# A 12-layer decoder kernel with its sixteen layer norms rewritten: statistics and scaling batch by batch instead of whole-tile passes

## The edit

The sum, the centring pass, the square on ScalarE, the second sum and the scaling pass are replaced. VectorE runs one `bn_stats` per batch (32 instructions of 128 columns; each gives mean and sum of squared deviations of even and odd elements), small operations join the halves to mean and variance, ScalarE takes the root, VectorE refines its reciprocal by the same two Newton steps in 8 instructions instead of 10. Then each batch is scaled by an instruction of its own that takes mean and reciprocal root as per-partition scalars. Without coefficients, VectorE does the batches of groups 0 to 4 (20 instructions) and ScalarE those of groups 5 to 7 (12), as `rec * x + shift`. With coefficients, VectorE does all, in two instructions a batch (64). TensorE starts on a group when that group is ready, the order of groups alternates between the two engines' (0, 5, 1, 6, 2, 7, 3, 4), ScalarE copies out the first five groups in that order and VectorE the last three.

```diff
--- before.py
+++ after.py
@@ -112,15 +112,21 @@
 def norm_stage(nc, m, name, transposed=True, src=None, affine=None):
 
     src = m.x if src is None else src
+    OWN = (5, 6, 7) if affine is None else ()
+    TURN = (0, 5, 1, 6, 2, 7, 3, 4) if affine is None else tuple(range(NG))
+    ACT_KEEPS = 5
     with Stage(nc, name) as st:
-        stat = st.sb("stat", [128, 4, NB])
-        sq = st.sb("sq", [128, NB, D])
+        pair = st.sb("pair", [128, NB, 6])
+        stat = st.sb("stat", [128, 5, NB])
         chain = Chain(st.sem("dve_order"))
-        centred, squared = st.sem("centred"), st.sem("squared")
-        var_ready, std_ready = st.sem("var_ready"), st.sem("std_ready")
-        normed, turned, copied = st.sem("normed"), st.sem("turned"), st.sem("copied")
+        var_ready, std_ready, scaled = st.sem("var_ready"), st.sem("std_ready"), st.sem("scaled")
+        normed, act_normed = st.sem("normed"), st.sem("act_normed")
+        turned, copied = st.sem("turned"), st.sem("copied")
         loaded = st.sem("loaded")
         coef = st.sb("coef", [128, 2, D]) if affine else None
+        V, A_ = nc.vector, nc.scalar
+        mean, var, root, rec, shift = (stat[:, i, :] for i in range(5))
+        even, odd = pair[:, :, 0:3], pair[:, :, 3:6]
         with nc.Block() as block:
             if affine:
                 @block.sync
@@ -130,62 +136,77 @@
 
             @block.vector
             def _(dve):
-                chain(dve, nc.vector.tensor_reduce(stat[:, 0, :], src[:], AX.X, ALU.add))
-                chain(dve, nc.vector.tensor_scalar(stat[:, 1, :], stat[:, 0, :], 1.0 / D, None, ALU.mult))
-                nc.vector.tensor_tensor(m.xn[:], src[:], over(stat[:, 1, :].unsqueeze(2), 128, NB, D),
-                                        ALU.subtract).then_inc(centred, 1)
-                dve.wait_ge(squared, 1)
-                chain(dve, nc.vector.tensor_reduce(stat[:, 2, :], sq[:], AX.X, ALU.add))
-                nc.vector.tensor_scalar(stat[:, 3, :], stat[:, 2, :], 1.0 / D, LN_EPS, ALU.mult,
-                                        ALU.add).then_inc(var_ready, 1)
+                for b in range(NB):
+                    ins = V.bn_stats(pair[:, b, :], src[:, b, :])
+                chain(dve, ins)
+                chain(dve, V.tensor_tensor(shift, even[:, :, 1], odd[:, :, 1], ALU.subtract))
+                chain(dve, V.tensor_tensor(shift, shift, shift, ALU.mult))
+                chain(dve, V.tensor_tensor(var, even[:, :, 2], odd[:, :, 2], ALU.add))
+                chain(dve, V.tensor_scalar(var, var, 1.0 / D, LN_EPS, ALU.mult, ALU.add))
+                V.scalar_tensor_tensor(out=var, in0=shift, scalar=0.25, in1=var, op0=ALU.mult, op1=ALU.add).then_inc(var_ready, 1)
+                chain(dve, V.tensor_tensor(mean, even[:, :, 1], odd[:, :, 1], ALU.add))
+                chain(dve, V.tensor_scalar(mean, mean, 0.5, None, ALU.mult))
                 dve.wait_ge(std_ready, 1)
-                chain(dve, nc.vector.reciprocal(stat[:, 1, :], stat[:, 0, :]))
-
-                chain(dve, nc.vector.tensor_tensor(stat[:, 2, :], stat[:, 3, :], stat[:, 1, :], ALU.mult))
-                chain(dve, nc.vector.tensor_tensor(stat[:, 2, :], stat[:, 2, :], stat[:, 1, :], ALU.mult))
-                chain(dve, nc.vector.tensor_scalar(stat[:, 2, :], stat[:, 2, :], -0.5, 0.5, ALU.mult, ALU.add))
-                chain(dve, nc.vector.tensor_tensor(stat[:, 2, :], stat[:, 2, :], stat[:, 1, :], ALU.mult))
-                chain(dve, nc.vector.tensor_tensor(stat[:, 1, :], stat[:, 2, :], stat[:, 1, :], ALU.add))
-
-                chain(dve, nc.vector.tensor_tensor(stat[:, 2, :], stat[:, 3, :], stat[:, 1, :], ALU.mult))
-                chain(dve, nc.vector.tensor_tensor(stat[:, 2, :], stat[:, 2, :], stat[:, 1, :], ALU.mult))
-                chain(dve, nc.vector.tensor_scalar(stat[:, 2, :], stat[:, 2, :], -0.5, 0.5, ALU.mult, ALU.add))
-                chain(dve, nc.vector.tensor_tensor(stat[:, 2, :], stat[:, 2, :], stat[:, 1, :], ALU.mult))
-                chain(dve, nc.vector.tensor_tensor(stat[:, 1, :], stat[:, 2, :], stat[:, 1, :], ALU.add))
-                ins = nc.vector.tensor_tensor(m.xn[:], m.xn[:], over(stat[:, 1, :].unsqueeze(2), 128, NB, D), ALU.mult)
+                chain(dve, V.reciprocal(rec, root))
+                for k in range(2):
+                    chain(dve, V.scalar_tensor_tensor(out=root, in0=var, scalar=-0.5, in1=rec, op0=ALU.mult, op1=ALU.mult))
+                    chain(dve, V.tensor_tensor(root, root, rec, ALU.mult))
+                    chain(dve, V.tensor_scalar(root, root, 0.5, None, ALU.add))
+                    chain(dve, V.scalar_tensor_tensor(out=rec, in0=root, scalar=1.0, in1=rec, op0=ALU.add, op1=ALU.mult))
                 if affine:
                     dve.wait_ge(loaded, 32)
-                    chain(dve, ins)
-                    chain(dve, nc.vector.tensor_tensor(m.xn[:], m.xn[:], over(coef[:, 0:1, :], 128, NB, D), ALU.mult))
-                    ins = nc.vector.tensor_tensor(m.xn[:], m.xn[:], over(coef[:, 1:2, :], 128, NB, D), ALU.add)
-                ins.then_inc(normed, 1)
+                else:
+                    V.scalar_tensor_tensor(out=shift, in0=mean, scalar=-1.0, in1=rec, op0=ALU.mult, op1=ALU.mult).then_inc(scaled, 1)
+                for g in range(NG):
+                    if g in OWN:
+                        continue
+                    for b in range(GB * g, GB * g + GB):
+                        if affine:
+                            V.scalar_tensor_tensor(out=m.xn[:, b, :], in0=src[:, b, :], scalar=mean[:, b:b + 1], in1=coef[:, 0, :],
+                                                   op0=ALU.subtract, op1=ALU.mult).then_inc(scaled, 1)
+                        else:
+                            ins = V.tensor_scalar(m.xn[:, b, :], src[:, b, :], mean[:, b:b + 1], rec[:, b:b + 1],
+                                                  ALU.subtract, ALU.mult)
+                    if affine:
+                        for b in range(GB * g, GB * g + GB):
+                            dve.wait_ge(scaled, b + 1)
+                            ins = V.scalar_tensor_tensor(out=m.xn[:, b, :], in0=m.xn[:, b, :], scalar=rec[:, b:b + 1],
+                                                         in1=coef[:, 1, :], op0=ALU.mult, op1=ALU.add)
+                    ins.then_inc(normed, 1)
+                dve.wait_ge(normed, NG - len(OWN))
                 if transposed:
-                    for g in range(1, NG, 2):
-                        dve.wait_ge(turned, g + 1)
-                        ins = nc.vector.tensor_copy(m.xt[:, g * GT:(g + 1) * GT], m.ps[:, g, :])
-                    ins.then_inc(copied, 1)
-                    dve.wait_ge(copied, 2)
-                else:
-                    dve.wait_ge(normed, 1)
+                    for i in range(ACT_KEEPS, NG):
+                        g = TURN[i]
+                        dve.wait_ge(turned, i + 1)
+                        V.tensor_copy(m.xt[:, g * GT:(g + 1) * GT], m.ps[:, g, :]).then_inc(copied, 1)
+                    dve.wait_ge(copied, NG)
 
             @block.scalar
             def _(act):
-                act.wait_ge(centred, 1)
-                nc.scalar.activation(sq[:], m.xn[:], ACT.Square).then_inc(squared, 1)
                 act.wait_ge(var_ready, 1)
-                nc.scalar.activation(stat[:, 0, :], stat[:, 3, :], ACT.Sqrt).then_inc(std_ready, 1)
+                A_.activation(root, var, ACT.Sqrt).then_inc(std_ready, 1)
+                if OWN:
+                    act.wait_ge(scaled, 1)
+                    for g in OWN:
+                        for b in range(GB * g, GB * g + GB):
+                            ins = A_.activation(m.xn[:, b, :], src[:, b, :], ACT.Identity, bias=shift[:, b:b + 1], scale=rec[:, b:b + 1])
+                        ins.then_inc(act_normed, 1)
+                    act.wait_ge(act_normed, len(OWN))
                 if transposed:
-                    for g in range(0, NG, 2):
-                        act.wait_ge(turned, g + 1)
-                        ins = nc.scalar.copy(m.xt[:, g * GT:(g + 1) * GT], m.ps[:, g, :])
-                    ins.then_inc(copied, 1)
-                    act.wait_ge(copied, 2)
+                    for i in range(ACT_KEEPS):
+                        g = TURN[i]
+                        act.wait_ge(turned, i + 1)
+                        A_.copy(m.xt[:, g * GT:(g + 1) * GT], m.ps[:, g, :]).then_inc(copied, 1)
+                    act.wait_ge(copied, NG)
 
             @block.tensor
             def _(pe):
                 if transposed:
-                    pe.wait_ge(normed, 1)
-                    for g in range(NG):
+                    for g in TURN:
+                        if g in OWN:
+                            pe.wait_ge(act_normed, OWN.index(g) + 1)
+                        else:
+                            pe.wait_ge(normed, g + 1)
                         for j in range(GB):
```

## The computation

```python
def _layernorm(x, axis=-1, eps=1e-05):
    m = jnp.mean(x, axis=axis, keepdims=True)
    v = jnp.var(x, axis=axis, keepdims=True)
    return (x - m) / jnp.sqrt(v + eps)

# inside L3_xattn; L3_ffn has two of the same kind (ln1, ln2)
h = _layernorm(f_diff, ln_g, ln_b)          # (x - mu) * rsqrt(var + eps) * g + b
mlp = gelu(h @ W1.T + b1) @ W2.T + b2
return _layernorm(mlp + f_diff, ln_g, ln_b)

x = x + _L0_attn_ref(_layernorm(x), ...)
x = x + _L0_xattn_ref(_layernorm(x), ctx, ctx)
x = x + _L0_ffn_ref(_layernorm(x), ...)
...                                          # L1, L2: attn, xattn, ffn
x = x + _L3_attn_ref(_layernorm(x), ...)
x = x + _L3_xattn_ref(_layernorm(x), ctx, ctx, ...)
x = x + _L3_ffn_ref(_layernorm(x), ...)
```

## Baseline

| | us |
|---|---|
| time, median of 3 runs | 6462.08 (6459.07 to 6464.8) |
| the profiled execution: its own time | 6466.82 |
| the profiled execution: span | 6464.9 |
| busy: PE / PEld / DVE / ACT / POOL | 4719.2 / 3688.6 / 3564.7 / 1978.5 / 878.3 |
| mean granted TensorE clock | 0.821 of full speed |

### Its profile

How to read it: one execution, slowest core, us unless ns; L and a number is a source line. 1 busy time by engine, 2 the same in 40 slices (tenths; PEclk the granted TensorE clock), 3 DMA queues, 4 the chain that set the end, 5 groups by cost and what they waited for, 6 DMA issues and landing times. The chain is left out here.

```text
span 6464.9 us, 81822 instructions
## 1 busy us (share of the span) xinstructions
PE 4719.2 (73%) x31704; PEld 3688.6 (57%) x31704; DVE 3564.7 (55%) x5763; ACT 1978.5 (31%) x4096; POOL 878.3 (14%) x493
## 2 busy tenths in 40 slices
PE   4612239999999999969977487785475945489858
PEld 2301237877788877856656355554364734356648
DVE  3386635565555655544443588886623563444454
ACT  1010113333333333323432455562032021233304
POOL 0000010000000000003213111110074410022203
PEclk6556669999999999969987798996597975799969
DMA  1000022111111111110001111110121000000011
GB/s 31 0 4 0 0 78 51 35 45 45 40 37 44 45 41 43 36 44 10 1 8 59 43 46 40 46 52 8 53 37 32 1 1 2 5 3 1 2 47 37
DMA packets 276132, 186.22 MB, mean 29 GB/s; under 512 B 213459, under 2 KB 245984, under 8 KB 266419
## 3 DMA queue, kind: packets, MB, share of 16 engines
q1 hardware_dynamic: 259730, 162.96, 8.8%
q0 software_dynamic: 16032, 18.17, 1.5%
HBM read 144.45 MB, written 36.63 MB: 28 GB/s over the span
## 5 line engine op out<-in xcount | busy, mean ns | idle before, releaser
L765 PE MATMUL banks<-x_norm_t,l1a_taps 128*128 128x128 f32 (+3 forms) x4096 | 544.3, 289 | 50.6 <-POOL l1a_taps L733 50.6
L765 PEld LDWEIGHTS banks<-x_norm_t,l1a_taps 128*128 128x128 f32 x4096 | 497.6, 199 | 105.2 <-POOL l1a_taps L733 51.0
L2380 PEld LDWEIGHTS banks<-l2a_state,ident 128*128 128x128 f32 x2048 | 274.8, 214 | 224.7 <-DVE l2a_state L2543 206.0
L2380 PE MATMUL banks<-l2a_state,ident 128*128 128x128 f32 x2048 | 291.0, 302 | 153.5 <-DVE l2a_state L2543 153.5
L190 PE MATMUL banks<-ident,x_norm 128*128 128x128 f32 x352 | 62.7, 361 | 425.7 <-DVE x_norm L155 249.4
L2534 DVE TENSOR_TENSOR_SCAN l2a_state<-l2a_decay,banks 128x1024 f32<-128x1024 f32 x128 | 292.2, 2283 | 71.1 <-PE banks L2369 69.2
L2464 ACT ACTIVATE l2a_decay<-l2a_dt,l2a_rate 128x127 f32<-128x127 f32 x1024 | 304.9, 388 | 21.5 <-DVE l2a_state L2534 21.2
L190 PEld LDWEIGHTS banks<-ident,x_norm 128*128 128x128 f32 x352 | 60.1, 195 | 428.3 <-DVE x_norm L155 251.3
L743 POOL TENSOR_TENSOR l1a_v<-l1a_v,l1a_k_root 128x1024 f32<-128x1024 f32 x32 | 60.8, 1900 | 1764.7 <-ACT l1a_k_root L978 1764.7
L926 ACT ACTIVATE x_norm<-banks 128x512 f32<-128x512 f32 x128 | 76.4, 597 | 676.8 <-PE banks L765 676.8
L1080 DVE TENSOR_TENSOR l1a_ctmp<-l1a_cy,l1a_ca 128x126 f32<-128x126 f32 (+22 forms) x992 | 253.4, 255 | 54.1 <-DMA l1a_ca<-l1a_blocks 21.6
(11 more groups left out here) (747 smaller groups left out, 11064.1 us busy)
## 6 DMA issues: line engine op xcount, KB each, us to landing
l1a_decay<-l1a_decay_rows SPq DMA_DIRECT2D x32, 1024.0 KB, 4.6
x_norm<-l2a_c_rows SPq DMA_DIRECT2D x32, 1024.0 KB, 4.6
l1a_ca<-l1a_blocks SPq DMA_DIRECT2D x64, 256.0 KB, 3.9
l1a_solved<-l1a_cy SPq DMA_DIRECT2D x64, 128.0 KB, 2.6
l1a_yb<-l1a_solved SPq DMA_DIRECT2D x32, 256.0 KB, 3.3
l1a_taps<-L_attn_conv_rows SPq DMA_DIRECT2D x4, 1536.0 KB
l1a_blocks<-ctx_tok SPq DMA_DIRECT2D x64, 64.0 KB, 1.9
l1a_blocks<-ctx_feat SPq DMA_DIRECT2D x64, 64.0 KB, 1.9
```

What stands on the lines that cost most here:

```text
L765: ins = E_.matmul(out[:, c * T + late:(c + 1) * T], taps[:, 3 - late, w], m.xt[:, b * T:(b + 1) * T - late], start=(late == 0), stop=(late ...
L2380: ins = E_.matmul(ps[:, 4 + c, j * T:(j + 1) * T], m.ident[:], state[h % RING][:, k * T:(k + 1) * T], start=(half == 0 and k == 0), stop=( ...
```

## A guess before measuring

The prediction took a serial VectorE chain, with ScalarE's square between, to bound each norm stage between barriers. Savings of 42 + 102 + 6 + 33 = 183 us gave 6280 us, range 6250 to 6350.

## Measured

New time over old: 0.9723, so faster.

The changed kernel takes 6277.74 us (median of 4 runs, 6272.35 to 6292.45) against 6460.57 us for the kernel before on the same chip: a ratio of 0.9723, 95% interval 0.9702 to 0.9743, 182.8 us less (the time before is now the median of four runs). The profiled execution was the longest of the four (its own time 6292.45 us), so its span stands above the median.

The account below looks back on a forecast made before the run.

Parts of the forecast that it names:

- each norm's time counts in full: Each layer norm stands alone between two barriers, so its time is added to the span in full; 183 us saved in all.
- independent short instructions overlap: Norm stages: independent VectorE instructions overlap, 0.21 us a statistics instruction; if they merely don't, about 95 us are saved.
- the stated main doubt: Price of one short instruction in the norms; without overlap and with stalls, 0.5 us each and a kernel of 6560 us.
- The price of a scale instruction: Scaling in the norms: 0.18 us for a VectorE scale by two scalars, 0.29 us on ScalarE; 20 scales take 3.6 us.
- the four plain stages: Norms without transposes or coefficients: 24.90 us becomes 14.3 us, a saving of 10.5 us in each of 4, 42 in all.
- The stages with transposes: Eight norms without coefficients: TensorE starts at about 11.4 us, the stage takes 18.3 us, saving 12.7 us each, 102 in all.
- The stages with coefficients: Norms with coefficients: 64 instructions of 0.26 us, 27.3 us without transposes; saving 6.5 us once and 11 us in each of 3.
- The form with three inputs: Scaling in norms with coefficients: 0.27 us an instruction, from 351 ns less 84 ns of overlap.

## Afterwards

### Why the prediction was right, and which of its steps missed

**The cause.** The kernel got 183 us shorter (6460.57 to 6277.74 us) because its 16 norm stages got 182 us shorter (520.0 to 338.0 us from barrier to barrier), and they did because the serial chain ahead of the transposes got shorter. Ahead of the reciprocal of the root there were two reductions over the whole tile, a centring pass and a wait for ScalarE's square, 17.7 us; now there are 32 statistics instructions (6.28 us) and small operations, 7.8 us in all. Those 9.9 us in each of 16 stages are 158 of the 182 us, and two Newton instructions less are 7 more. Put into the kernel before on their own, the new statistics took 90 us off the norm stages; the new scaling and turning on their own took 27 us; 7 us of the Newton steps are in both. The remaining 72 us, 4.5 us a stage, need both, since only then does nothing need the centred tile and its pass of 4.43 us can go.

**Why overlap of the engines gave little, net.** Without their overlap, turning by groups or ScalarE's share of the scaling, the changed kernel's norm stages get 47 and 28 us longer. But scaling batch by batch costs VectorE more than the passes it replaces: 8.3 us for 32 batches against one pass of 4.43 us, and with coefficients 16.8 us against three passes, 13.3 us. Over 16 stages that is about 60 us (an estimate from these durations), which the overlap has to pay for first. Some 17 of the 182 us are left for scaling and turning together.

**That each norm's time counts in full: right.** The prediction took the barriers around each norm to mean that its saving reaches the end undiminished. The norm stages got 182.0 us shorter, and the kernel 182.8 us. The sublayers between them took 5944.6 us before and 5952.4 us after in one execution each, and 5935 to 5945 us in six variants that leave them alone.

**That independent short instructions overlap: right.** It was the stated main doubt: with no overlap the forecast saving would have halved to about 95 us. The forecast was 0.21 us a statistics instruction, inferred from pairs of 686 ns instructions that cost 644 ns on average; it measured 0.196 us for a duration of 0.276 us. With a wait behind each, a step was 0.327 us and the 16 stages took 67 us more. The Trainium skill, Vector Engine (DVE) Microarchitecture Reference, section 5.2, Measured stream behaviour on trn2, gives 1.0417 ns a column and about 75 ns an instruction after queue overlap. An estimate by that page is 0.208 us for 128 columns; the trace, 0.196 us, is close to it. The Trainium skill, VectorE: DVE Perf Modes, section "The DRAIN you can't avoid", says that a next instruction that is not held starts earlier, and also that a semaphore behind each of eight copies cost nothing extra. With the first the trace agrees; for the second, on these 128-column statistics instructions the measurement is 0.13 us more for each, and the measurement decides.

**The price of a scale instruction: missed.** The forecast was 0.18 us for VectorE's scale by two scalars and 0.29 us for ScalarE's; the steps were 0.26 and 0.39 us. For VectorE the prediction charged nothing for reading two per-partition scalars, and its 0.18 us had no row behind it: the rows that it names hold no scale of one tensor by scalars. With constants in their place VectorE's step fell to 0.14 us and with one scalar to 0.20 us: about 62 to 68 ns each. For ScalarE it took 368 ns less the overlap from an activation in another stage that reads one such scalar, its bias, and charged nothing for the second: with one scalar the step is 0.30 us, near the 0.29 us forecast, and with the second the instruction grew from 388 to 480 ns. So VectorE's 20 scales took 5.2 us and not 3.6, a plain norm 15.3 us and not 14.3 (the cheaper statistics and small operations gave back 0.6 us), and the four plain stages gave 38 us, not 42. The Trainium skill, ScalarE: Activation LUTs, section "What ACT_TABLE_LOAD costs", puts about 93 ns on each such operand and lets neighbours overlap by about 93 ns; the trace's 92 ns between one scalar and two agrees, and so does the step, 87 ns shorter than the duration.

**The stages with transposes: right, 103 us against 102 forecast,** but not because the scale was priced well. There the scaling runs beside TensorE, which began at 11.3 us into the stage (11.4 forecast) and then set the pace: its 32 transposes ran without a pause (in one of the eight stages they waited about 0.1 us for a group) and took 5.3 to 6.7 us. From the first instruction to the last the eight stages took 17.7 to 18.8 us, 18.4 us on average (18.3 forecast); the differences follow the granted clock, since a transpose follows the last in 0.213 us at the 1.2 GHz level and in 0.110 us at 2.4 GHz. The dearer scales were hidden. Made to wait until all groups were scaled, TensorE cost these eight stages 4.1 us each and the three with coefficients 4.8 us each, 47 us in all. ScalarE's share of the scaling, dear as its steps are, is worth 28 us: VectorE alone took 3.1 us more in a plain stage and 1.9 us more in one with transposes.

**The stages with coefficients: right, 42 us against 39 forecast.** The form with three inputs was priced from an instruction of the same form in another stage, 351 ns, which already reads a per-partition scalar (347 ns in these norms); less the overlap that gave 0.27 us, and two rounds of 32 at 0.26 us were put into the sum. The trace shows 2.10 us for each group of eight, 0.26 us a step. This term came from a row of the same form, the plain scale's did not, and it held where that missed.

The total, 6280 us forecast and 6277.74 measured, owes part of its closeness to errors that cancel: the four plain stages gave 4.2 us less than forecast, the others together 3.3 us more (0.6 us the plain ones with transposes, 1.7 and 1.0 us those with coefficients with and without transposes), and inside a stage the cheaper statistics (0.4 us) made up for a part of the dearer scales.

### What to carry to other kernels

Count passes over the whole tile first: a statistics instruction for each batch beat sum, centring, square and sum although it made 32 instructions of one or two, and it did so even with a wait behind each (the norm stages took 405 us against 520 before). Without the waits a short VectorE instruction cost 0.2 us and not 0.33, and that brought them to 338 us. Look for what a change allows only together with another one: here over a third of the gain came from a pass that neither half could drop alone. Price a new instruction from one in the trace with the same operands, scalars included.

### What the runs showed of the hardware

- A scalar read from SBUF for each partition costs 62 to 68 ns on VectorE (216, 278 and 346 ns for a 128-column scale with none, one and two) and 92 ns on ScalarE for the second (388 to 480 ns); none of it is hidden when the instructions run back to back (steps of 0.14, 0.20 and 0.26 us; on ScalarE 0.30 and 0.39 us). The figures with constants and with one scalar are from one execution.
- A statistics instruction over 128 float32 columns has a duration of 276 ns and a step of 0.196 us; with a wait behind each the duration reads 294 ns and the step is 0.327 us.
- A 128-column scale by two constants on VectorE takes 216 ns, where a two-tensor operation of the same size in this kernel takes 292 ns (l1a_ctmp, 128x128), and it repeats every 0.14 us. Over 4096 float32 columns a copy took 2.29 us and a two-tensor operation 4.43 us, so a one-tensor form can run at about twice the rate; whether that is the reason for the 0.14 us was not tried.
- A 128x128 float32 transpose on TensorE starts 0.213 us behind the last one at a granted clock of 0.50 and 0.110 us at 1.00. In the eight plain norms with transposes 14 to 28 of the 32 ran at the lower clock, and the stages took 18.70 to 20.03 us from barrier to barrier.
